# The last batch's routing: order of the residual products, and who squares and normalises

**Trace summary.** One profiled execution on the slowest core, in us unless ns is written; L12 is line 12 of the kernel. 1 busy time (PEld: TensorE's weight loads), 2 busy tenths in 40 slices (PEclk: granted clock), 3 DMA queues, 4 the chain that ended last, 5 costly groups with the idle time before them and its releaser, 6 DMA issues. The chain is left out here.

```text
span 328.6 us, 4162 instructions
## 1 busy us (share of the span) xinstructions
PE 290.6 (88%) x852; PEld 137.8 (42%) x853; DVE 287.0 (87%) x473; ACT 236.0 (72%) x644; POOL 243.2 (74%) x174
## 2 busy tenths in 40 slices
PE   2993599998999899979999989997999997986992
PEld 2841444343335344434443533454443533452552
DVE  2536999999999999999999999999999999554584
ACT  2419689999989989759868989574897672703550
POOL 4030299999999999849999999984999985692000
PEclk9998589999999999979999999999999999997999
DMA  7500402322223113211213412331113220001001
GB/s 194 163 0 9 155 33 56 105 65 68 61 65 103 66 64 94 75 60 45 83 37 92 122 59 62 84 96 34 33 64 92 71 96 0 2 2 32 0 0 37
DMA packets 14857, 21.18 MB, mean 64 GB/s; under 512 B 1639, under 2 KB 6123, under 8 KB 14830
## 3 DMA queue, kind: packets, MB, share of 16 engines
q1 hardware_dynamic: 14830, 20.90, 21.5%
HBM read 19.71 MB, written 1.18 MB: 64 GB/s over the span
## 5 line engine op out<-in xcount | busy, mean ns | idle before, releaser
L541 POOL TENSOR_TENSOR prod<-hs,C_sb 128x1024 f32<-128x1024 f32 (+1 forms) x64 | 147.7, 2324 | 31.9 <-DVE hs L913 31.7
L913 DVE TENSOR_TENSOR_SCAN hs<-dA,Dps 128x512 f32<-128x512 f32 x128 | 148.4, 1199 | 0.0
L1167 PE MATMUL Yps<-prod,ident 128*128 128x512 f32 x256 | 121.0, 602 | 0.7 <-POOL prod L541 0.2
L655 ACT ACTIVATE dA<-delta,A 128x511 f32<-128x511 f32 x128 | 84.3, 719 | 9.4 <-DVE hs L913 4.6
L879 DVE TENSOR_TENSOR Dps<-dx,Bps 128x512 f32<-128x512 f32 x128 | 80.9, 676 | 0.6 <-PE Bps L1178 0.5
L1167 PEld LDWEIGHTS Yps<-prod,ident 128*128 128x128 f32 x256 | 48.1, 192 | 56.0 <-issue 46.4
L1178 PE MATMUL Bps<-bc,selB 96*128 96x512 bf16 x64 | 25.1, 392 | 18.4 <-DVE Dps L879 10.5
L839 ACT ACTIVATE ew<-G,w 128x128 f32<-128x128 f32 x104 | 28.2, 406 | 12.2 <-issue 10.8
L1294 PE MATMUL G<-M,h2T 128*128 128x512 f32 x64 | 32.6, 623 | 1.6 <-issue 0.9
L1232 PE MATMUL G<-hT,Wc 128*128 128x512 f32 (+3 forms) x64 | 28.6, 592 | 0.0
L1329 PE MATMUL G<-W,h2T 128*128 128x512 f32 x52 | 26.6, 591 | 0.0
(11 more groups left out here) (167 smaller groups left out, 397.6 us busy)
## 6 DMA issues: line engine op xcount, KB each, us to landing
C_sb<-rows_dram SPq DMA_DIRECT2D x64, 256.0 KB, 3.1
x_sb<-in_x SPq DMA_DIRECT2D x4, 256.0 KB, 5.3
out<-x_sb SPq DMA_DIRECT2D x3, 256.0 KB, 2.3
W<-in_W SPq DMA_DIRECT2D x1, 576.0 KB, 6.4
wm<-in_wmod SPq DMA_DIRECT2D x1, 384.0 KB, 3.5
Win<-in_W_in SPq DMA_DIRECT2D x1, 256.0 KB, 4.3
ew<-in_VgT SPq DMA_DIRECT2D x1, 256.0 KB, 5.8
out<-x_sb SPq DMA_DIRECT2D x2, 128.0 KB, 2.5
```

Source lines behind the costliest of these rows:

```text
L541: pool.tensor_tensor(prod[:, s % NPB, 0:halves], hs[:, s % NHB, 0:halves], C_sb[:, s % NC].unsqueeze(1).to_broadcast([P, halves, T]), ALU. ...
L655: act.activation(dA[:, s % ND, h, 1:T], delta[:, q % 2, h, 1:T], ACT.Exp, scale=A[:, h, n:n + 1]).then_inc(dA_half if h == 0 else dA_ready, 1)
L913: vec.tensor_tensor_scan(hs[:, s % NHB, h], dA[:, s % ND, h], Dps[:, h], 0.0, ALU.mult, ALU.add).then_inc(scan_done, 1)
L1167: mm = pe.matmul(Yps[:, h], ident[:, :], prod[:, s % NPB, h], start=False, stop=(n == NS - 1))
```

**Timings so far.**

| what | value |
|---|---|
| median of 3 runs | 331.85 us (330.28 to 332.84) |
| profiled execution | 330.5 us, its span 328.6 us |
| busy share PE / DVE / ACT / POOL | 88% / 87% / 72% / 74% |
| tail: `h2T` copy starts | 298.04 us |
| tail: VectorE, one tile's copy and four squares | 1.83 us (307.11 to 308.94) |
| tail: ScalarE, four squares with their sums | about 1.15 us |
| tail: one expert product of 512 columns (3 matmul records) | 1.07 us |
| tail: from the comparison `lt` to the weights `w` | 4.05 us (311.48 to 315.53) |
| tail: 16 mixing operations of VectorE | 315.64 to 322.6 us |
| tail: last VectorE operation ends | 324.4 us |

**Computes.**

```python
x = x + ga * attn(layernorm(x) * (1 + ca) + sa)
h = layernorm(x) * (1 + cb) + sb
xe = einsum('ti,eir->ter', h, Vg)
proj = einsum('ter,eir->tei', xe, Vg)
residuals = norm(h[:, None, :] - proj, axis=-1)      # 8 per token
rw = softmax(-residuals, axis=1)
w = rw where rw > 1/8 and among the top 2 of its token, normalised to sum 1
x = x + gb * (h @ Wp.T + bp + sum_e w[:, e] * (h @ We[e].T + be[e]))
```

**Modification.** The second norm of the last batch is divided: VectorE normalises tiles 0 and 1, ScalarE tiles 2 and 3, for which ScalarE negates two means ahead of its rstd and forms two shifts after it. The expert products of tile 0 (`pe_c00`, `pe_c01`) move from between the residual products to behind all eight of them. The squares of `rb` of tile 3 move from ScalarE to VectorE, so that each of the two engines has four sets.

```diff
 
 
 TAIL = [
-    "vec_y0", "vec_y1", 10, "pe_wout", "vec_x2", "act_rstd2", "norm2", 12, "pe_xT2", "act_h2T",
-    "pe_ra0", "pe_rb0", "sq_ra0", "sq_rb0", "pe_ra1", "pe_rb1", "sq_ra1", "sq_rb1", "pe_c00",
-    "pe_ra2", "pe_rb2", "sq_ra2", "sq_rb2", "pe_c01", "pe_ra3", "pe_rb3", "sq_ra3", "sq_rb3",
+    "vec_y0", "vec_y1", 10, "pe_wout", "vec_x2", "act_negmean", "act_rstd2", "norm2", 12, "pe_xT2", "act_h2T",
+    "pe_ra0", "pe_rb0", "sq_ra0", "sq_rb0", "pe_ra1", "pe_rb1", "sq_ra1", "sq_rb1", "pe_ra2", "pe_rb2", "sq_ra2", "sq_rb2",
+    "pe_ra3", "pe_rb3", "sq_ra3", "sq_rb3", "pe_c00", "pe_c01",
     "vec_ranka", "act_sqrt", "count_ties", "vec_gate1", "act_gexp", "vec_rankb", "pe_base", "act_base",
     "pe_c10", "pe_c11", "pe_c20", "pe_c21", "vec_gate2", "vec_any", "act_c20", "act_c21", "vec_mix0",
     "pe_c30", "pe_c31", "act_c30", "act_c31", "pe_s2", "vec_mix1", "pe_any", "vec_half0", "sp_half0", "vec_flag", "pe_s3",
...
                     norm_of(0, q)
                 elif name == "norm2" and q < NB - 1:
                     norm_of(1, q)
+                elif name == "act_negmean":
+                    act.wait_ge(stats_ready[1], NT * (q + 1))
+                    act.wait_ge(xn_ready[1], NT * q)
+                    act.activation(shift[:, 1, 0:2], mv[:, 1, 2:4, 0], ACT.Identity, scale=-1.0).then_inc(mean_negated[1], 1)
+                elif name == "norm2":
+                    act.wait_ge(mean_negated[1], q + 1)
+                    act.wait_ge(rstd_ready[1], q + 1)
+                    act.wait_ge(xT2_done, q)
+                    for j in range(2, NT):
+                        act.activation(shift[:, 1, j:j + 1], shift[:, 1, j - 2:j - 1], ACT.Identity, scale=rstd[:, 1, j:j + 1]
+                                       ).then_inc(shift_ready[1], 1)
+                    for j in range(2, NT):
+                        act.wait_ge(shift_ready[1], q + j - 1)
+                        act.activation(xn[:, 1, j], x_sb[:, q, j], ACT.Identity, scale=rstd[:, 1, j:j + 1],
+                                       bias=shift[:, 1, j:j + 1]).then_inc(xn_ready[1], 1)
                 elif name == "act_rstd1":
                     rstd_of(0, q)
                 elif name == "act_rstd2":
...
                         act.activation(g[:, e * P:(e + 1) * P], g[:, e * P:(e + 1) * P], ACT.Square,
                                        accum_out=r2[:, q, j, e:e + 1]
                                        ).then_inc(sqa_some if e < NE // 2 - 1 else sqa_done, 1)
-                elif name[:5] == "sq_rb" and (q < NB - 1 or name == SQ_LAST):
+                elif name[:5] == "sq_rb" and q < NB - 1:
                     j = int(name[-1])
                     k = NT * q + j
                     g = G[banks[(f"pe_rb{j}", q)][0]]
                     act.wait_ge(rb_done, k + 1)
-                    if q == NB - 1:
-                        act.wait_ge(sqb_done, k)
                     for e in range(NE // 2):
                         act.activation(g[:, e * P:(e + 1) * P], g[:, e * P:(e + 1) * P], ACT.Square,
                                        accum_out=r2[:, q, j, NE // 2 + e:NE // 2 + e + 1]
...
                     vec.wait_ge(rstd_ready[1], q + 1)
                     vec.wait_ge(stats_ready[1], NT * (q + 1))
                     vec.wait_ge(xT2_done, q)
-                    for j in range(NT):
+                    for j in range(2):
                         vec.tensor_scalar(xn[:, 1, j], x_sb[:, q, j], mv[:, 1, j, 0:1], rstd[:, 1, j:j + 1],
-                                          ALU.subtract, ALU.mult).then_inc(xn_ready[1], 1)
+                                          ALU.subtract, ALU.mult).then_inc(xn_some, 1)
                 elif name == "vec_taps":
 
                     vec.wait_ge(win_in, 16)
...
                                       ALU.add).then_inc(x2_ready, 1)
                     vec.wait_ge(x2_ready, q + 1)
                     stats_of(1, q, x_sb)
-                elif name[:5] == "sq_rb" and q == NB - 1 and name != SQ_LAST:
+                elif name[:5] == "sq_rb" and q == NB - 1:
                     j = int(name[-1])
                     k = NT * q + j
                     g = G[banks[(f"pe_rb{j}", q)][0]]
...
                 elif name == "pe_xT2":
                     g = shared(name, q)
                     for j in range(NT):
-                        pe.wait_ge(xn_ready[1], NT * q + j + 1)
+                        if q < NB - 1:
+                            pe.wait_ge(xn_ready[1], NT * q + j + 1)
+                        elif j < 2:
+                            pe.wait_ge(xn_some, j + 1)
+                        else:
+                            pe.wait_ge(xn_ready[1], NT * q + j - 1)
                         mm = pe.transpose(g[:, j * P:(j + 1) * P], xn[:, 1, j], ident[:, :])
                     mm.then_inc(xT2_done, 1)
                 elif name in ("pe_taps0", "pe_taps1"):
```

More of the change, by code:

```diff
@@ L148 @@
 ]
-SQ_LAST = f"sq_rb{NT - 1}"
 SILUS = ("act_x0", "act_x1", "act_z0", "act_z1")
@@ L275, in adaln_mamba_experts @@
         normT_done = [xT_done, xT2_done]
+        xn_some = sem("xn_some")
         mean_negated = [sem(f"mean_negated{i}") for i in range(2)]
```

**Predicted.** The prediction took the tail as a chain through single engines: late second norm, then TensorE pacing the squares. Gains 2.1 + 2.9 = 5.0 us at full clock, 3.5 with the dip; taking 4.5 gave 327.4 us, range 325.8 to 329.8.

**After the run.** New time over old: 0.9843, so faster.

The changed kernel takes 327.49 us where the kernel before takes 331.82: ratio 0.9843, 95% interval 0.9802 to 0.9884. One of its four executions took 504.49 us at a mean granted clock of 0.567: the ratio and its interval leave it out, the median counts it and would be 327.42 us without. Its profiled execution took 327.4 us, with a span of 325.6.

The account below looks back on a forecast made before the run.

Parts of the forecast that it names:

- the second norm, which the prediction put at 2.1: Tail, second norm: with tiles 2 and 3 on ScalarE, the residual products start 2.1 us earlier.
- ScalarE's two normalisations: Second norm in the tail: forecast at 0.6 us, after one small operation (0.2) and two shifts (0.45).
- help from an idle engine: Second norm: ScalarE, idle there, takes tiles 2 and 3; tile 3 ready near 295.5 instead of 297.6.
- one risk only: Second norm: VectorE's second operation might fall behind GpSimd's next sum, making the gain about 1 us less.
- TensorE paced the squares: Residual products: VectorE's copies follow at 2.79 us, its own step is 1.83, so it waits 0.97 for TensorE.
- VectorE would pace them afterwards: Squares, expert products behind: 1.9 us to first copy, four steps of 1.85, comparison at +9.4 to 9.7 instead of +12.6.
- 2.9 us at full clock: First residual product to comparison: gain of the stage with expert products behind, VectorE's added step (1.83) included.
- 1.4 with a dip to half clock: Residual products: if TensorE's half clock around 301 us returns, it delays the second copy; about 1.4 of 2.9 is kept.
- the dip should mostly go: Residual products: TensorE's half clock was expected mostly to vanish, as the idle stretch ahead of the products shortens.
- 3.5 us with the dip and 5.0 without: Total gain in the tail: 2.1 + 2.9 = 5.0 at full clock, 3.5 if TensorE's half clock returns; 4.5 taken.
- That fourth set on VectorE was rightly counted as a cost inside the sum: Squares: the step added to VectorE (1.83) was included in the forecast of the comparison at +9.4 to 9.7.
- The rival that TensorE stays at half clock through all residual products: Also through first four expert products: last sums at +32 instead of +21.6, time near 337 us; slower by over 1%: 0.03.

**Why the prediction came out right, and which of its steps did not hold.**

**The outcome and its main cause.** 327.4 us was forecast, 327.49 measured; the kernel before takes 331.82. The main cause, 2.10 of the 3.45 us by which the two traces differ from the residual add to the comparison, is the second norm, which the prediction put at 2.1. VectorE's four normalising operations took 3.49 us and the last ended only with GpSimd's last sum. With two of them on ScalarE the first residual product starts 5.17 us behind the residual add instead of 7.27. With the norm put back on VectorE alone, and everything else changed, it was 7.42 again and the kernel took 330.27 us. ScalarE's two normalisations took 0.86 us where 0.6 was forecast, but the last tile was ready 3.87 us behind the residual add, as forecast (3.86). The other 1.35 us come from the residual products, below.

**What lay beneath it.** The prediction took the gain as help from an idle engine. With all four operations on VectorE and GpSimd's sums held back until they are done, they took 1.12 us instead of 3.48, the products started at 4.90, and the kernel took 325.04 us. So the cause is that VectorE's operations were held while GpSimd ran. In the kernel before, the first, third and fourth took 0.69, 1.28 and 1.42 us, and each ended 0.08 us behind one of GpSimd's sums, which take 1.26 to 1.32; the second began between two sums and took 0.34, as all four did without GpSimd. The prediction had seen the two end together and drew on it for one risk only. The Trainium skill says in "SBUF — State Buffer", section "SBUF: two separate sides", that the pair of ports shared by VectorE and GpSimd is an exclusive lock, held for a whole instruction by whichever engine took it first, and that VectorE needs it for two-port modes. By that rule an operation that comes behind a sum waits for the sum's end, and the trace agrees in the three operations that ended with a sum; that `tensor_scalar` ran in a two-port mode here is not shown by a row.

**The residual products and squares.** The prediction said that TensorE paced the squares because the expert products lay between, that VectorE would pace them afterwards, and that this was worth 2.9 us at full clock and 1.4 with a dip to half clock. The traces of before and after, both with the dip, differ by 1.35 us. At full clock the changed order took 9.53 us from the first product to the comparison and the old order, with the four squares of VectorE kept, 11.21. The mechanism was right in the main, and so was the estimate with the dip. VectorE does not quite set the pace alone afterwards: its copies follow each other at 1.72 and 2.18 us in turn at full clock, and ahead of the longer step it waits 0.36 us for TensorE, which by the trace had waited 0.20 us for VectorE's squares. The 2.9 compared a stage without the dip with one that had it (12.57); at equal clock the order is worth 1.68, and with the fourth set of squares on VectorE, which costs 0.35, about 1.3 by estimate, hardly other than the 1.35 with the dip in both.

**The step that failed: "the dip should mostly go".** It was expected to vanish because TensorE's idle stretch gets shorter. The stretch did: between the empty products (whose results nobody reads) and the first residual product TensorE is idle for 3.6 us before and for 1.7 after. Yet both traces of the changed kernel have the dip (granted clock 0.50, 1.2 of 2.4 GHz), about 0.9 us behind the first product and 3.4 us long, and it costs 1.69 us (11.22 against 9.53). What brings it is not settled: of four traces with the same work ahead of the residual products the two of the changed kernel have half clock, and the two of its variants (the expert products between again, the last squares on ScalarE) have none. So the work ahead in the tail doesn't decide it alone, and one profile can't tell which a change brings. More empty products ahead went with full clock in one trace and 325.88 us; that is agreement, not proof. Whether the dip comes and goes between executions of one kernel isn't shown either. Their mean granted clocks do differ, from 0.967 to 0.973 in seven executions of the changed kernel. By estimate that is 4 us of half clock more or less (0.006 of 326 us, doubled, as half clock takes half of it away) somewhere in the kernel. The Trainium skill says in "TensorE: Matmul & The Clock Gate", section "What's actually happening", that one kernel shows a different number of slow products at its start from run to run. In this stage no two executions of one kernel differ; those seven mean clocks alone agree, as far as the amount of half clock goes.

**How the sum still met the time.** The prediction gave 3.5 us with the dip and 5.0 without, and took 4.5 between. From the residual add on, the two traces differ by 3.45, which is the case with the dip. The whole spans differ by 3.0 (328.6 and 325.6), as the changed kernel reaches that add 0.44 us later. The medians differ by 4.3. The remaining 1.3 us are not in these two traces: the profiled execution of the kernel before took 330.5 us while its median is 331.8, and that of the changed kernel lies at its median. A longer half clock in other executions of the kernel before could account for it, as with the norm on VectorE one trace had 6.8 us of it instead of 3.4, but the mean clocks don't bear it out. Of 23 further executions of the kernel before, the 15 at 0.966 or 0.967, the level of the profiled one, took 329.95 to 332.88 us (median 331.84), and the 8 at 0.960 to 0.962 took 331.31 to 333.32 (median 331.94). The cause stays open. That 327.4 and 327.49 lie so close is therefore in part luck: with the 3.5 us of the case that came, the forecast would have been 328.35.

**What held.** The gate's arithmetic and the mixing behind the comparison take 12.47 us before and 12.48 after, so the expert products moved behind cost nothing. TensorE's last sums were forecast to end 21.6 us behind the first residual product at full clock, just level with VectorE's half; in the kernel with more empty products they ended at 21.4. The expert products ahead of them ended at 17.5 there, where 16.4 was forecast, which cost nothing: from the comparison on that kernel takes 12.47 as well. With the last four squares back on ScalarE the comparison came 0.35 us earlier than in that kernel, VectorE then waited 0.18 us for TensorE's last sums, and 0.26 was given back. That fourth set on VectorE was rightly counted as a cost inside the sum. The risk that VectorE's second norm operation falls behind GpSimd's next sum did not come: it began 0.13 us ahead of that sum and took 0.33 us. That was close: in the kernel before, an operation that began 0.07 us ahead of a sum was held. The rival that TensorE stays at half clock through all residual products came in no trace; the longest such stretch was 6.8 us.

**What to carry to other kernels.**

When an operation of VectorE between SBUF tiles is several times longer than its fellows, look at what GpSimd runs beside it before giving the work to a third engine: moving GpSimd's work out of the way may give the same or more, here 4.90 us against 5.17, with no new operations. A product that nobody waits for yet belongs behind those on which another engine waits, and its worth is less than its own length where the waiting engine has work of its own: two products of 1.07 us moved behind gave 1.68 us here, at equal clock. Before a stage is compared between two traces, compare TensorE's granted clock in it: here a dip of 3.4 us hid the whole worth of the order in one comparison.

**What the runs showed of the hardware that was not expected.**

VectorE's `tensor_scalar` on 128x128 f32 took 0.34 us alone and up to 1.42 us while GpSimd worked, but its batch-norm statistics were not held: four in 0.87 us in the kernel before, while GpSimd ran its sum of 1.27 us.

```profile
292.12 1.27 POOL L612 TENSOR_TENSOR acc<-ew 128x512 f32<-128x512 f32 x1
292.37 0.87 DVE L886 BATCH_NORM_STATS2 stats<-x_sb 128x6 f32<-128x128 f32 x4
```

And TensorE's clock was halved for 3.4 us, about 0.9 us into steady residual products, in the tail of the changed kernel and not in that of two of its variants with the same work ahead. No idle gap of TensorE in the 3 us ahead of it was longer than 0.92 us.
